# Three small attentions: first operand rows placed from on-chip tiles, row maxima negated and split off VectorE, and zeroing and expert-stage order rearranged

**Profiler page.** The page is one execution under the profiler, slowest core; times in us unless marked ns, Lnnn a source line. Parts: engine busy times, 40 slices in busy tenths (PEclk is TensorE's granted clock), DMA queues, the critical chain, the costliest instruction groups (busy, mean ns, idle before and its releaser), DMA issues. The chain is left out here.

```text
span 2761.1 us, 36945 instructions
## 1 busy us (share of the span) xinstructions
PE 2502.4 (91%) x12475; PEld 1554.3 (56%) x12475; DVE 1542.5 (56%) x4128; ACT 1038.0 (38%) x2022; POOL 700.1 (25%) x902
## 2 busy tenths in 40 slices
PE   7888899979899999799968987999999999988999
PEld 4224677734688886577742342255576666652355
DVE  5867233367566677333358747845535363647844
ACT  1463122223444443222224732731454463632631
POOL 2123577610000001477721230210121120230200
PEclk9899999989999999999989998999999999998999
DMA  4331355521000001255541122101100000012101
GB/s 155 114 124 53 107 162 160 187 67 34 16 13 12 13 12 50 73 162 162 168 130 34 22 69 66 47 24 33 44 8 18 8 18 8 1 62 69 47 24 44
DMA packets 98407, 180.89 MB, mean 66 GB/s; under 512 B 27488, under 2 KB 52592, under 8 KB 97594
## 3 DMA queue, kind: packets, MB, share of 16 engines
q1 hardware_dynamic: 75122, 119.62, 14.6%
q0 software_dynamic: 18432, 44.11, 5.3%
q10 hardware_dynamic: 4680, 14.94, 1.4%
HBM read 133.76 MB, written 52.53 MB: 67 GB/s over the span
## 5 line engine op out<-in xcount | busy, mean ns | idle before, releaser
L907 ACT ACTIVATE e<-ps 128x1024 f32<-128x1024 f32 (+3 forms) x384 | 296.0, 809 | 305.9 <-PE ps L818 298.9
L798 PE MATMUL ps<-ks,qs 96*128 96x512 bf16 (+3 forms) x768 | 250.7, 358 | 30.8 <-DVE raw L925 15.9
L925 DVE CUSTOM_DVE_ANT_0 ps<-ps,mask 128x128 f32<-128x128 f32 (+3 forms) x512 | 243.0, 503 | 54.0 <-PE ps L798 53.3
L785 POOL TENSOR_SCALAR_AFFINE_SELECT e<-e 128x256 f32<-128x256 f32 x256 | 105.1, 417 | 543.0 <-ACT e L907 542.0
L1478 PE MATMUL ps<-expert_w_in,xt 128*128 128x352 f32 x768 | 239.4, 462 | 0.0
L818 PE MATMUL ps<-qs,ks 99*128 99x512 bf16 (+3 forms) x768 | 204.0, 335 | 25.8 <-DMA qs<-neg 21.8
L1439 POOL DMA_INDIRECT scratch_expert_out<-y,to_row x192 | 200.9, 1046 | 89.1 <-issue 54.3
L1127 POOL DMA_INDIRECT rows<-scratch_expert_in,from_row x192 | 186.2, 970 | 94.9 <-issue 43.0
L798 PEld LDWEIGHTS ps<-ks,qs 96*128 96x128 bf16 x768 | 71.5, 99 | 222.9 <-DVE raw L925 88.2
L144 PE MATMUL ps<-mask_band,ident_bf 128*128 128x320 bf16 x751 | 130.8, 327 | 60.3 <-PEq L108 60.3
L837 PE MATMUL ps<-e,v 128*17 128x512 f32 (+3 forms) x1536 | 181.9, 500 | 2.9 <-issue 1.3
(11 more groups left out here) (290 smaller groups left out, 4666.6 us busy)
## 6 DMA issues: line engine op xcount, KB each, us to landing
expert_w_in<-in_expert_w_in SPq DMA_DIRECT2D x64, 352.0 KB, 3.9
scratch_expert_out<-zero ACTq DMA_DIRECT2D x24, 512.0 KB, 4.2
expert_w_out<-in_expert_w_out SPq DMA_DIRECT2D x64, 176.0 KB
choices<-scratch_expert_out SPq DMA_DIRECT2D x10, 1024.0 KB, 6.4
qs<-scratch_q_parts SPq DMA_DIRECT2D x152, 64.0 KB, 2.2
scratch_q_parts<-q SPq DMA_DIRECT2D x18, 256.0 KB
ks<-scratch_k_parts SPq DMA_DIRECT2D x24, 192.0 KB, 3.0
w<-in_diff_w SPq DMA_DIRECT2D x4, 1027.0 KB, 4.8
```

Source lines behind the costliest of these rows:

```text
L798: nc.tensor.matmul(ps[:, at:at + w], qs[0:ROWS, h * T + i * P:h * T + (i + 1) * P], keys, start=True, stop=True).then_inc(ready.sem, 1)
L907: nc.scalar.activation(e[:, g % e_ring, :, 0:w], k.ps[:, bank:bank + 2, 0:w], ACT.Exp).then_inc(e_ready.sem, 1)
L925: nc.vector.tensor_tensor_reduce(bank, bank, mask[:, BANK - w:BANK], 1.0, -3.0e38, ALU.add, ALU.max, best).then_inc(freed.sem, 1)
```

**Old kernel.**

| | before |
|---|---|
| median of 3 runs | 2768.33 us |
| the profiled execution, its own time | 2762.88 us |
| its span in the profile | 2761.1 us |
| granted TensorE clock, mean | 0.957 |
| PE busy (share of the span) | 2502.4 us (91%) |
| DVE busy | 1542.5 us (56%) |
| ACT busy | 1038.0 us (38%) |
| POOL busy | 700.1 us (25%) |

**Task.**

```python
x = x + mha(layernorm(x));   x = x + moe(layernorm(x)); x = x + shifted(layernorm(x)); x = x + moe(layernorm(x))
x = x + mqa(layernorm(x));   x = mla_block(x);          x = x + differential(layernorm(x)); x = mla_block(x)

# mha; mqa shares one key and one value head, mla builds q and k from latents and rotary parts
scores = einsum('bthd,bshd->bhts', q, k) * HD ** -0.5
y      = softmax(scores + causal) @ v
out    = y.reshape(T, H * HD) @ Wo + bo

# moe
w, idx = top_k(softmax(x @ Wr.T), 6);  w = w / sum(w)
ye     = silu(xe @ w_gate) * (xe @ w_up) @ w_down      # xe: rows gathered per expert, dropped over capacity
out    = sum_k(w_k * ye[idx_k]) + shared_expert(x)
```

**Change tried.** For `mha` and `mqa`, the rows of the first pair are placed into `qs` and `ks` straight from the on-chip tiles of the parts, each part as soon as it is made; the stores to DRAM, which the later pairs use, come behind. For `mla` the first pair is still read from DRAM, but `qs` on SyncE's queue and `ks` on ScalarE's. The first maxima are moved ahead of the rows of the third pair. The dummy products ahead of the first pieces become 12, 12 and 100 (from 70, 45 and 105). The turned maxima are negated by ScalarE and split by four operations of GpSimd, in place of four operations of VectorE. Half of the zeroing moves from `mha` to the first `moe` layer. In a `moe` layer, two of four pairs of the shared expert's output come ahead of the list of slots, the rows of two experts are fetched ahead, and three choices (from one) are loaded inside the loop over experts.

```diff
-BUSY_UNTIL_STACK = {"mha": 70, "mqa": 45, "mla": 105}
+BUSY_UNTIL_STACK = {"mha": 12, "mqa": 12, "mla": 100}
...
+    def place(self, eng, side, heads, j, runs, out, done):
+        starts = [sum(3 - part for part in range(run)) for run in range(3)]
+        rows = [starts[run] + j for run in range(3 - j)] if runs else [starts[j] + n for n in range(3 - j)]
+        for row in rows:
+            for h in range(heads):
+                eng.dma_start(out[row * HD:(row + 1) * HD, h * T:(h + 1) * T], self.tiles[side][j][h * HD:(h + 1) * HD, 0, :])\
+                    .then_inc(done.sem, 16)
...
         @block.sync
         def _(sp):
-            for n in range(EARLY):
-                for j in range(3):
-                    store_part(sp, n, j)
-            sp.wait_ge(stored.sem, stored.at(48 * EARLY))
-            if kind == "mqa":
-                stack_copies(sp, ks, stack_of(k, "k", bass.ds(0, 1)), slice(0, T), shared_stacked)
-            stack_pair(k, kind, sp, 0, qs, ks, stacked)
-            if EARLY < U:
-                sp.wait_ge(late_stored.sem, late_stored.at(48 * (U - EARLY)))
+            if kind == "mla":
...
+                stack_copies(sp, qs, stack_of(k, "q", bass.ds(0, 2)), bass.ds(0, 2 * T), stacked)
+            else:
+                for n, j in ((0, 0), (1, 0), (0, 1), (0, 2), (1, 1), (1, 2)):
+                    wait_part(sp, n, j)
+                    if n == 0:
+                        parts_of.place(sp, "q", 2, j, kind == "mqa", qs, stacked)
+                    elif kind == "mqa":
+                        parts_of.place(sp, "k", 1, j, False, ks, shared_stacked)
+                    else:
+                        parts_of.place(sp, "k", 2, j, True, ks, stacked)
+                for n in range(1 if kind == "mqa" else 2):
+                    for j in range(3):
+                        parts_of.store(sp, units[n][0], units[n][1], j, stored)
...
+            def split_maxima(r):
+                rows = 2 * (rounds[r][2] - rounds[r][1])
+                found, (high, middle, low) = neg[0:rows, 0, :], [part[0:rows, :] for part in parts]
+                left = neg[0:rows, 1, :]
+                pool.wait_ge(negated.sem, negated.at(r + 1))
+                if r:
+                    pool.wait_ge(moved.sem, moved.at(pieces_moved(r)))
+                nc.gpsimd.tensor_copy(high, found).then_inc(parts_made.sem, 1)
+                pool.wait_ge(parts_made.sem, parts_made.at(r * 4 + 1))
+                nc.gpsimd.tensor_tensor(left, found, high, ALU.subtract).then_inc(parts_made.sem, 1)
+                pool.wait_ge(parts_made.sem, parts_made.at(r * 4 + 2))
+                nc.gpsimd.tensor_copy(middle, left).then_inc(parts_made.sem, 1)
+                pool.wait_ge(parts_made.sem, parts_made.at(r * 4 + 3))
+                nc.gpsimd.tensor_tensor(low, left, middle, ALU.subtract).then_inc(parts_made.sem, 1)
...
+                nc.scalar.activation(neg[0:rows, 0, :], ps[0:rows, at:at + P], ACT.Copy, scale=-1.0).then_inc(negated.sem, 1)
...
-            def negate(r):
-                rows, at = 2 * (rounds[r][2] - rounds[r][1]), (MAX_BANK + uses["turn", r] % ring) * BANK
-                dve.wait_ge(turned.sem, turned.at(r + 1))
...
-                nc.vector.tensor_scalar(parts[0][0:rows, :], found, -1.0, None, ALU.mult).then_inc(parts_made.sem, 1)
-                dve.wait_ge(parts_made.sem, parts_made.at(r * 3 + 1))
-                nc.vector.scalar_tensor_tensor(neg[0:rows, :], found, -1.0, parts[0][0:rows, :], ALU.mult, ALU.subtract).then_inc(freed.sem, 1)
-                dve.wait_ge(freed.sem, freed.at(uses["turn", r] + 1))
-                nc.vector.tensor_copy(parts[1][0:rows, :], neg[0:rows, :]).then_inc(parts_made.sem, 1)
-                dve.wait_ge(parts_made.sem, parts_made.at(r * 3 + 2))
-                nc.vector.tensor_tensor(parts[2][0:rows, :], neg[0:rows, :], parts[1][0:rows, :], ALU.subtract)\
-                    .then_inc(parts_made.sem, 1)
...
+            if kind != "mla":
+                for side, c in late:
+                    for j in range(3):
+                        parts_of.store(sp, side, c, j, late_stored)
+                sp.wait_ge(parts_stored.sem, parts_stored.at(48 * (1 if kind == "mqa" else 2)))
             stack(1)
+            move_maxima(0)
             stack(2)
-            for r in range(2):
-                move_maxima(r)
+            move_maxima(1)
             stack(3)
...
-    DOWN = [7, 3, 4, 5]
+    DOWN = [7, 0, 3, 4]
-    units = [(m, n) for m in range(NS) for n in range(2)]
+    units = [(m, n) for n in range(2) for m in range(NS)]
+    FETCHED = 2
...
+            pe.wait_ge(hidden.sem, hidden.at(len(units) // 2))
+            for n in range(2):
+                make_down(n)
...
-                if e == E0 - 2:
-                    load_choice(0)
-            for r in range(1, K0 - 1):
+                if e >= E0 - 3:
+                    load_choice(e - E0 + 3)
+            for r in range(3, K0 - 1):
                 load_choice(r)
...
-                if e >= E0 - 1:
-                    add_choice(e - E0 + 1)
-            for r in range(2, K0 - 1):
+                if E0 - 3 <= e < E0:
+                    add_choice(e - E0 + 3)
+            for r in range(K0 - 2, 2, -1):
                 add_choice(r)
...
+                if layer == 0 and e < ZERO_DMAS:
+                    act.wait_ge(zeros.sem, 2)
+                    act.dma_start(zeroed_slots(k, 1, e), zero[:]).then_inc(k.count("slots_zeroed").sem, 16)
...
-ZERO_DMAS = 24
+ZERO_DMAS = 12
```

More of the change, by code:

```diff
@@ L339, in stack_pair, with stacked_after, __init__, store @@
         stack_runs(sp, ks, stack_of(k, "k", heads), cols, stacked)
-def stacked_per_pair(kind):
-    return 16 * (3 if kind == "mqa" else 6 + 3)
+def stacked_after(kind, pairs):
+    if pairs == 0:
+        return 0
+    first = {"mha": 24, "mqa": 12, "mla": 9}[kind]
+    return 16 * (first + (pairs - 1) * (3 if kind == "mqa" else 9))
+class Parts:
+    def __init__(self, k, kind, st):
+        self.k, self.kind = k, kind
+        self.k_rows = HD if kind == "mqa" else P
+        self.tiles = {"q": [st.sb(f"q{j}", [P, C, T], BF16) for j in range(3)],
+                      "k": [st.sb(f"k{j}", [self.k_rows, 1 if kind == "mqa" else C, T], BF16) for j in range(3)]}
+    def store(self, eng, side, c, j, done):
+        rows = P if side == "q" else self.k_rows
+        size = HD // 2 if self.kind == "mla" else HD
+        heads = rows // size
+        dim, head = (c * size, 0) if self.kind == "mla" else (0, c * heads)
+        eng.dma_start(self.k.dram[side + "_parts"][j, dim:dim + size, head:head + heads, :].rearrange("d h t -> h d t"),
+                      self.tiles[side][j][:, c, :]).then_inc(done.sem, 16)
+    def place(self, eng, side, heads, j, runs, out, done):
[5 more added lines that the diff above has]
+                    .then_inc(done.sem, 16)
 class SmallWeights:
@@ L396, in small_projections @@
     U = len(units)
-    EARLY = U if kind == "mla" else 2
     scale = HD ** -0.5
@@ L407, in small_projections @@
         n_loads = weights.n_loads
-        parts = {"q": [st.sb(f"q{j}", [P, C, T], BF16) for j in range(3)],
-                 "k": [st.sb(f"k{j}", [k_rows, 1 if kind == "mqa" else C, T], BF16) for j in range(3)]}
+        parts_of = parts_of or Parts(k, kind, st)
+        parts = parts_of.tiles
         left = {"q": st.sb("qr", [P, C, T]), "k": st.sb("kr", [k_rows, 1 if kind == "mqa" else C, T])}
@@ L649, in small_projections, with zeroed_slots, small_attention_stage @@
             c.base += U
-        stored.base += 48 * EARLY
-        late_stored.base += 48 * (U - EARLY)
+        if kind == "mla":
+            stored.base += 48 * U
         shared_stacked.base += 96 * int(kind == "mqa")
-def small_attention_stage(k, kind, qs, ks, v, ot, wo, bo, target):
+def zeroed_slots(k, layer, n):
+    rows = k.dram["expert_out"][layer * (SLOTS // 2):(layer + 1) * (SLOTS // 2), :].rearrange("(p a) n -> p (a n)", p=P)
+    width = SLOTS // 2 * D // P // ZERO_DMAS
+    return rows[:, n * width:(n + 1) * width]
+def small_attention_stage(k, kind, parts_of, qs, ks, v, ot, wo, bo, target):
     nc, d = k.nc, k.dram
     shared_k = kind == "mqa"
-    stacked, shared_stacked, per_pair = k.count("parts_stacked"), k.count("shared_stacked"), stacked_per_pair(kind)
+    stacked, shared_stacked = k.count("parts_stacked"), k.count("shared_stacked")
+    parts_stored, late_stored = k.count("parts_stored"), k.count("late_parts_stored")
     ready, freed, reduced = k.count("max_scores"), k.freed("max_scores_freed"), k.count("max_reduced")
     turned, parts_made, moved = k.count("max_turned"), k.count("max_parts"), k.count("max_moved")
+    negated = k.count("max_negated")
     st_ready, e_ready, masked = k.count("scores_ready"), k.count("exps_ready"), k.count("exps_masked")
@@ L672, in small_attention_stage @@
     pairs, ring, e_ring, ahead = H // 2, 3, 4, 2
+    late = {"mha": [("q", 1), ("k", 1)], "mqa": [("q", 1)], "mla": []}[kind]
```

(87 more changed lines are left out.)

57 lines of the change are left out of this document (26 added, 31 removed).

**Forecast.** The prediction saw a slow start, then a nearly gapless TensorE, in the small attentions. Starts 19 us, steady part 3 net and expert layers 2 each made 26: 2768.3 - 26 = 2742 us, range 2718 to 2762.

**After the run.** The kernel now needs 1.6% less time.

The changed kernel takes 2725.59 us (median of 4 runs, 2718.71 to 2728.91); the kernel before, timed beside it, takes 2770.60 us (2766.04 to 2773.64). The ratio is 0.9836, with a 95% interval of 0.9811 to 0.9861: 45 us less. The profiled execution of after took 2718.71 us, its span is 2716.9 us (before 2762.88 and 2761.1), so the two traces differ by 44.2 us.

A forecast was written before the change was run, and what follows sets the result against it.

The forecast's parts named there:

- the steady part: Small attentions after their start: VectorE loses about 1.05 us in each of 36 rounds, mostly slack; 3 us net gain.
- the expert layers: Expert layers: less to load and add after the last expert, shared output made in a wait; 2 us gain each.
- The starts: First transposed scores earlier by 8 us in `mha`, 5 in `mqa`, some 6 in both `mla` together; 19 us.
- the way to a slower kernel: 24 placements and six stores cancel the starts' gain, slower split delays scores about 1 us most rounds; 2790 us; slower 0.07.
- most of what VectorE gains is slack: Steady rounds: TensorE waits only 15.9 us for freed banks over the span, so most of VectorE's gain saves no time.
- The feared longer chain through ScalarE and GpSimd: Steady rounds: longer way from turned maxima to moved rows, GpSimd's masks behind the split; counted within the 3 us net.
- fewer choices to load and add at the end: Expert layers, after the last expert: less left to load and add; part of the 2 us gain per layer.

**Why the prediction came out right, and where its terms did not.**

The time was forecast at 2742 us within 2718 to 2762, faster; it is 2725.6 us, inside the range and faster. But the sum was 26 us and the gain 45 us, so the range held and the sum did not. No single cause carries the 45 us. In the trace the earlier first scores gave 17.7 us, the steady part of the small attentions 16.2 us and the expert layers 15.6 us, and layers that the change does not touch took 6.2 us back.

- **The starts, forecast at 19 us: right in sum, not in its parts, and that is luck.** From the layer's start to the first transposed scores the four attentions gained 3.9 us (`mha`, forecast 8), 4.0 us (`mqa`, forecast 5) and 7.1 and 2.7 us (`mla`, forecast 6 together), 17.7 us in all. The largest single effect lies here: the moved maxima stand ahead of the third pair's rows on SyncE's queue. With that order alone undone the kernel took 2748.8 us and kept 16.6 of its 45.0 us. Of the 28.4 us that went, some 13 are in `mha` and `mqa`, where the order only makes good the late stores (six and three) that the change itself moved from ScalarE's queue to SyncE's; in the two `mla` layers the first scores came 5.8 and 4.1 us later without it, which is in sum all that these layers gained there. In `mha` the forecast 8 us became 3.9 because what the forecast had named as the way to a slower kernel was half true: the 24 placements keep SyncE busy from 24.18 to 39.82 us, the six stores behind them until 45.04, and TensorE idles 5.37 us for the stage to end. From the first pieces to the first scores it then took 19.5 us, as before (19.7), since the late stores and the second pair's rows stand ahead of the maxima. Sending the first rows through DRAM again put the first scores back by only 5.5 us in the two layers. The halved zeroing, which had no term, has a share as well: with all of it in `mha` the first scores came 54.7 us behind the layer's start, as before, against 50.8 us, or 52.0 us in two other kernels with the same start.
- **The steady part, forecast at 3 us net: it gave 16.2 us.** That is the shortening of the four spans from first to last transposed scores. The step that failed is that TensorE waits only 15.9 us for freed banks over the span, so that most of what VectorE gains is slack. Those 15.9 us were a wait on the path, and the change removed 9.7 us of it (6.2 us are left); a steady round went from 14.77 to 14.52 us. With the four operations back on VectorE alone, rounds were at 14.78 us, the wait at 14.8 us, the spans 8.3 us longer, and the kernel took 2730.9 us. With the maxima behind the third pair's rows again the spans were 4.1 us longer, and the next point has 4.4 us: together about the 16.2 us. The feared longer chain through ScalarE and GpSimd did not hold the scores: after the change TensorE waited for moved maxima for 0.7 us in `mqa` and the two `mla` layers together, and in all four attentions for GpSimd's masks for 2.6 us (1.0 before).
- **A part of the steady gain had no term at all: the halved zeroing.** The rounds of `mha` were at 14.8 to 16.2 us before, and the zeroing held them: with all zeroing in `mha` again its scores took 135.3 us from first to last, not 130.9. Behind a burst of three 512 KB zeroing DMAs, three issues on SyncE's queue took 3.70 us, not 1.94, with the maxima behind them, and ScalarE, which issues the burst, idled 1.23 us ahead of its next exponential. TensorE's waits for maxima and for masks grew by 0.8 and 2.2 us; how much is due to either way stays open.
- **The expert layers, forecast at 2 us each: they gave 9.4 and 6.2 us.** The step that failed is the estimate itself, which took no row of the routing stage. TensorE stood idle for 7.03 us ahead of the list of slots and then made 14.04 us of shared output behind it, and only at the end of that did the stage end; 6.43 us of waiting for the second expert's rows followed, and the experts began. Half of the output moved into the idle time. With the routing stage as before the first expert products came 75.0 and 78.2 us behind the layers' starts, against 64.1 and 67.0, and the kernel took 2736.5 us. Fetching a second expert's rows ahead was worth 0.4 us of it: it removes that wait, but its fetches now end the stage, for which TensorE waits 5.04 us (1.18 with one expert's rows fetched). The other thing that the forecast named, fewer choices to load and add at the end, brought nothing: with the choices as before the two layers' expert parts changed by 0.2 us in sum, in traces that differ by a few us in these parts.
- **What went the other way and was not forecast:** `shifted` and the dense stages, untouched, were 5.9 us longer in the trace, at mean granted clocks of 0.98, 0.95 and 0.94 against 0.99, 0.97 and 0.97. In the kernel with the maxima split by VectorE again these stages had 0.98, 0.97 and 0.96. What sets the moment of these falls was not found.

The list of slots itself went from 5.85 to 4.24 us for the same 96 products: behind 7.03 us of idling the granted clock was 0.69, a mean between the two levels of 1.2 and 2.4 GHz, and behind shared-output products it was 1.00, the upper level. The windows show it (length, busy PE, PEld, DVE, ACT, POOL, granted clock, DMA share, GB/s); first before, the idle stretch and the list, then after, the output and the list:

```profile
267.10:274.10 7.00, 0.01 (x1) 0.00 (x0) 6.86 (x6) 5.23 (x9) 6.06 (x3) 0.76 0.00 1
274.10:279.80 5.70, 5.67 (x96) 5.70 (x97) 0.69 (x2) 0.00 (x0) 0.00 (x0) 0.69 0.20 46
```

```profile
255.00:262.10 7.10, 7.07 (x33) 5.89 (x31) 6.96 (x6) 5.37 (x10) 6.23 (x3) 1.00 0.02 3
262.20:266.30 4.10, 4.10 (x97) 4.10 (x97) 0.66 (x2) 0.00 (x0) 0.00 (x0) 1.00 0.29 66
```

The Trainium skill, "TensorE: Matmul & The Clock Gate", section "What's actually happening", has the same as a rule: "the default state is throttled, and activity releases the throttle." These two stretches agree with it; no run here undoes the idling alone.

**What to carry to other kernels.**

Where one queue issues all DMAs, read its timeline as one reads an engine's: what must land first must be issued first, and a shorter way for the data is worth only what the queue leaves of it (here the order of two calls decided over more than the way around DRAM). A wait for a bank that is short but comes in every round is on the path when the waiting engine is the full one, as TensorE was here (91% of the span); price it by the round, not as slack. And work that closes a stage is best moved into an idle stretch ahead of the stage's last chain; look for that stretch in each stage before giving a stage a flat estimate.

**What the runs showed of the hardware that was not expected.**

- Issuing is not free and not constant. A placement of 32 KB from tile to tile took 0.65 us of SyncE's queue (24 in 15.6 us). Three loads of `ks` rows took 1.35 us in most places. In the steady rounds of `mha` they took 1.84 to 2.29 us directly behind one or two zeroing DMAs from ScalarE's queue (after), and 2.69 to 3.85 us directly behind three (the kernel before, and the one with all zeroing in `mha`). The zeroing is not all of it: far from any, such a group took 2.54 us early in `mha` after and 2.89 us in the first `mla` before. The Trainium skill, "Trainium Kernel Development and Optimization", section "Key Constraints", says that DMAs issued from different engines all run on the same 16 DMA engines and interleave, and that several issuers save only issue time. These rows fit that, and add that the issue time of one queue was longer while the other's transfers ran.
- GpSimd does the same 16x128 operations in 418 ns (subtraction) and 279 ns (cast); VectorE took 284 and 214 ns before. As GpSimd was mostly idle there (busy 26.4 of the 138.0 us of `mha`'s scores before), the slower engine made the faster kernel.
- The granted clock once stayed at its lower level while TensorE was busy without a gap. In the last round of `mha` of the kernel with the first rows through DRAM it fell at about 183 us, after a stretch of 7.50 us in which TensorE was busy for 5.32 us and waited once for 1.28 us; from 184 to 195 us it was 0.50, with TensorE busy throughout, and by 197 us it was 1.00 again. The 19.53 us of that round, against 14.16 us after, are mostly this. Why it stayed low so long was not found.
